# Self-attention score maxima: one instruction for the banks of two heads instead of one for each head

**Trace summary.** How to read it: one execution, slowest core, us unless ns; L and a number is a source line. 1 busy time by engine, 2 the same in 40 slices (tenths; PEclk the granted TensorE clock), 3 DMA queues, 4 the chain that set the end, 5 groups by cost and what they waited for, 6 DMA issues and landing times.

```text
span 3218.5 us, 32466 instructions
## 1 busy us (share of the span) xinstructions
PE 2532.2 (79%) x11538; PEld 1680.8 (52%) x11538; DVE 1310.9 (41%) x2768; ACT 887.3 (28%) x1970; POOL 689.9 (21%) x767
## 2 busy tenths in 40 slices
PE   4887978878587539993899969899886369999934
PEld 2554545546355427782344646444555138888812
DVE  5555344542644501013556352755434313333204
ACT  0534234442242002220446222545221001111100
POOL 3321330222100030004200132010320432222270
PEclk7999989999698569996899979999987679999967
DMA  9000000000002032312000000000000314555430
GB/s 354 1 1 1 1 1 1 1 1 1 13 0 105 0 126 86 117 57 61 1 1 1 1 1 1 1 1 1 1 1 1 128 55 173 200 200 194 159 103 28
DMA packets 65153, 175.15 MB, mean 54 GB/s; under 512 B 6657, under 2 KB 45697, under 8 KB 56833
## 3 DMA queue, kind: packets, MB, share of 16 engines
q0 software_dynamic: 21504, 96.49, 8.7%
q1 hardware_dynamic: 43536, 77.18, 6.7%
HBM read 123.18 MB, written 50.46 MB: 54 GB/s over the span
## 4 chain that ended last, share of the span: by engine, by line
PE 64%; DVE 12%; issue 10%; another core or an unknown queue 5%; POOL 5%; ACT 3%; DMA 1%; DVEq 0%; SPq 0%; POOLq 0%; ACTq 0%
PE PS L1923 8%; PE PS L542 8%; PE PS L933 5%; PE PS L924 5%; PE PS L1708 4%; PE PS L1722 4%; PE PS L1935 4%; PE PS L565 4%; PE PS L486 3%; PE PS L883 3%; PE PS L521 2%; PE PS L723 2%; PE PS L1841 2%; ACT arena L595 2%
## 5 line engine op out<-in xcount | busy, mean ns | idle before, releaser
L542 PE MATMUL PS<-arena 64*128 64x512 f32 (+3 forms) x1024 | 330.9, 583 | 73.3 <-ACT arena L595 62.3
L595 ACT ACTIVATE arena<-PS,arena 128x512 f32<-128x512 f32 (+3 forms) x512 | 306.4, 607 | 290.3 <-DVE arena L637 269.9
L637 DVE TENSOR_REDUCE arena<-PS 128x1 f32<-128x512 f32 (+3 forms) x512 | 276.0, 583 | 124.2 <-PE PS L548 115.1
L1923 PE MATMUL PS<-arena 128*128 128x256 f32 (+1 forms) x1152 | 257.4, 379 | 0.9 <-DVE arena L1959 0.9
L274 POOL TENSOR_TENSOR arena<-arena 128x4 f32<-128x4 f32 x53 | 55.6, 1050 | 941.7 <-DVE arena L285 373.2
L542 PEld LDWEIGHTS PS<-arena 64*128 64x128 f32 x1024 | 125.9, 192 | 220.9 <-ACT arena L595 182.3
L1923 PEld LDWEIGHTS PS<-arena 128*128 128x128 f32 (+1 forms) x1152 | 207.7, 180 | 41.5 <-issue 1.1
L817 POOL TENSOR_TENSOR arena<-arena 128x512 f32<-128x512 f32 x144 | 118.2, 826 | 474.5 <-ACT arena L790 466.9
L565 PE MATMUL PS<-arena 128*128 128x128 f32 x1280 | 184.2, 292 | 24.1 <-ACT arena L595 20.1
L1841 PE MATMUL PS<-arena 128*128 (+1 forms) x192 | 98.6, 669 | 123.7 <-issue 94.7
L565 PEld LDWEIGHTS PS<-arena 128*128 128x128 f32 x1280 | 150.2, 150 | 74.3 <-ACT arena L595 35.4
(11 more groups left out here) (333 smaller groups left out, 4031.4 us busy)
## 6 DMA issues: line engine op xcount, KB each, us to landing
arena<-e SPq DMA_DIRECT2D x8, 2048.0 KB, 8.6
arena<-slots SPq DMA_DIRECT2D x56, 256.0 KB, 2.7
yslots<-arena POOLq DMA_DIRECT2D x56, 256.0 KB, 7.8
slots<-zeros SPq DMA_DIRECT2D x1, 12288.0 KB, 40.3
slots<-zeros SPq DMA_DIRECT2D x1, 5120.0 KB, 35.6
arena<-w3a SPq DMA_DIRECT2D x1, 4106.0 KB, 13.2
arena<-w3b SPq DMA_DIRECT2D x1, 3593.0 KB, 21.2
arena<-slots SPq DMA_DIRECT2D x8, 384.0 KB, 8.9
```

What stands on the lines that cost most here:

```text
L542: ins = nc.tensor.matmul(PS[:, hh, 0:w], q[:, t * P:(t + 1) * P], k[:, 0:w], start=True, stop=not cfg["causal"])
L595: nc.scalar.activation(PRB[m % 6][:, 0:w], PS[:, hh, 0:w], ACT.Exp, bias=nmax[:, m:m + 1], accum_out=rsum[:, col:col + 1]).then_inc(s["pro ...
L637: nc.vector.tensor_reduce(nmax[:, m:m + 1], PS[:, hh, 0:w], AX, ALU.max, negate=True).then_inc(s["nmax"], 1)
L1923: ins = nc.tensor.matmul(PS[0:n, 2 * c + up, 0:BN], wbuf3[i][:, off:off + n], xsT3[i][:, k, :], start=k == 0, stop=k == KC - 1)
```

**Old kernel.**

| | value |
|---|---|
| median of 3 runs | 3217.32 us (3217.18 to 3218.46) |
| time of the profiled execution | 3220.28 us |
| its span | 3218.5 us |
| granted TensorE clock, mean | 0.882 |
| TensorE matmul busy | 2532.2 us (79%) |
| VectorE busy | 1310.9 us (41%) |
| ScalarE busy | 887.3 us (28%) |
| chain that ended last | TensorE 64%, VectorE 12%, issue 10% |
| score maxima (line 637), 512 instructions | 276.0 us busy, 124.2 us idle ahead |
| exponentials (line 595), 512 instructions | 306.4 us busy, 290.3 us idle ahead, 269.9 of it for line 637 |

**Computes.**

```python
# layer 0, H = 16, D = 16
att = jnp.einsum('bhqd,bhkd->bhqk', q, k) * scale
causal = jnp.tril(jnp.ones((T, T), bool))
att = jnp.where(causal[None, None], att, -jnp.inf)
y = jnp.einsum('bhqk,bhkd->bhqd', jax.nn.softmax(att, axis=-1), v)
...
# layer 3, H = 16, D = 32
a = jax.nn.softmax(jnp.einsum('bhsd,bhtd->bhst', q, k) * D ** (-0.5), axis=-1)
if causal:
    s, t = (a.shape[-2], a.shape[-1])
    mask = (jnp.arange(t)[None, :] > jnp.arange(s)[:, None]).astype(a.dtype)
    a = a * mask
o = jnp.einsum('bhst,bhtd->bhsd', a, v)
```

**Change tried.** The helper `top(n, hh)` now waits until the scores of heads hh and hh + 1 are both there, reduces the two banks in one instruction (128 x 2 x w in, 128 x 2 out), and adds 2 to `nmax`. It is called for heads 0 and 2 in place of all four. Nothing else is changed: TensorE, ScalarE and the order of VectorE's other work are as before.

```diff
--- before.py
+++ after.py
@@ -631,11 +631,12 @@
             ring, at_step = ring_of(cfg)
 
             def top(n, hh):
                 w = widths(STEPS[n][1], cfg["causal"])[1]
                 m = n * 4 + hh
-                v.wait_ge(s["scores"], tally(cfg, it, "scores", m + 1))
-                nc.vector.tensor_reduce(nmax[:, m:m + 1], PS[:, hh, 0:w], AX, ALU.max, negate=True
-                                        ).then_inc(s["nmax"], 1)
+                v.wait_ge(s["scores"], tally(cfg, it, "scores", m + 2))
+                nc.vector.tensor_reduce(nmax[:, m:m + 2], PS[:, hh:hh + 2, 0:w], AX, ALU.max, negate=True
+                                        ).then_inc(s["nmax"], 2)
 
             def turn(n, first, count):
                 t = STEPS[n][1]
@@ -661,14 +662,12 @@
             for n in range(len(STEPS) + 1):
                 if n < len(STEPS):
                     top(n, 0)
-                    top(n, 1)
                 if n >= 2:
                     shared_out(n - 2)
                 if n >= 1:
                     turn(n - 1, 0, 1)
                 if n < len(STEPS):
                     top(n, 2)
-                    top(n, 3)
                 if n == 0:
                     dve_project(v, s, it, cfg, "v")
                 if n >= 1:
```

**After the run.** Change in run time: +1.8%.

| | before | after |
|---|---|---|
| median | 3218.64 us (3217.18 to 3222.51, 8 runs) | 3278.23 us (3275.49 to 3284.10, 8 runs) |
| span of the profiled execution | 3218.5 us | 3279.6 us |
| mean granted clock in it | 0.882 | 0.871 |

The ratio is 1.0185 (95% interval 1.0174 to 1.0196): the change costs 60 us, 1.9%. Forecast were 3258 us and at most 3275.

A forecast was written before the change was run, and what follows sets the result against it. Neither engine is full where the change acts; a loop through three engines sets the pace. Layer 3's 25 us and layer 0's 19 us make 44 us, less a few for slack and the shorter pair: 3258 us, between 3238 and 3275.

The forecast's parts named there:

- a loop through three engines: Layer 3: maximum, exponential, next scores, turning of the probabilities, VectorE's copy, next maximum; comes round every 4.57 us.
- TensorE's clock: Whole kernel: a granted clock that falls as TensorE idles more would add to the loss; no amount given.
- Layer 0's term: Layer 0: first exponentials of pairs late by 1.2 us a group, 19 us for 16 groups; some may be absorbed.
- the 3 us taken off for slack: Off the summed 44 us: a few us for slack, as where ScalarE's copy separates pairs, and the shorter pair.
- layer 3's term: Layer 3: three of four steps of a group pass through a maximum, 16 groups x 3 x 0.53 = 25 us.
- The parts 0.27, 0.40 and 0.53: Layer 0: lateness in us of a pair's first exponential at w = 256, 384 and 512.
- The strongest way to the other side: Late exponentials fall into slack, loop keeps 4.57 us, about 3215 us; chances: faster by over 0.2% 0.03, within 0.2% 0.04.

**Why the prediction was wrong.**

In what follows a pair is two neighbouring heads, a step the four heads of one query tile, and a group four such steps, which in layer 0 work on w = 128, 256, 384 and 512 keys and in layer 3 on 512 each. A step is measured from the exponential of its third head to that of the next step, and called at full clock where TensorE's granted clock was full both in the kernel before and in the one compared.

**The main cause.** The change makes the first exponential of each pair wait until the second bank's maximum is taken too, and that exponential lies on the loop that paces the self-attentions. With all 512 single maxima kept, but announced to ScalarE only with the second of a pair, the kernel took 3280.73 us against 3278.23 us for the merged instruction and 3218 us before. The exponentials waited 336.5 us for maxima in that run and 335.4 us in the changed kernel, before 269.9 us. The longer steps make up 47 of the 61 us between the two profiled executions. The width of the instruction, its two banks and the number of instructions have no part in it that shows. Where the late exponential is off the loop, nothing is lost: with only heads 0 and 1 merged the full-clock steps of layer 3 kept their length.

**Direction, mechanism and duration were right.** The forecast said: VectorE is not full (41% busy), its maximum stands in a loop through three engines, and the first maximum of a pair comes 0.53 us later while the pair ends only 0.07 us sooner. Measured: 1218 ns for the merged maximum against 683 ns, loops of layer 3 longer by 0.53 to 0.54 us, and 0.06 us saved. The Trainium skill, "Perfetto Trace Analysis", section "Optimizing Scalar/DVE Operations", says that grouping operations can help if the engine is saturated, and that breaking instructions up can help where an unsaturated engine causes bubbles on others. The traces agree: VectorE was 41% busy and gave back 16 us of busy time, and the idle time ahead of ScalarE's exponentials grew from 290.3 to 345.4 us.

**The size was wrong: 41 us forecast, 60 measured, 3 us above the top of the range.** The step that failed is the sum: it put TensorE's clock at nothing, and that term is worked out at about 14 us. Layer 0's term was 4 us too small, the 3 us taken off for slack did not come, and layer 3's term came out by luck.

- *The clock was left out of the sum.* The forecast named it as a risk, with no amount. In the profiled executions the lengthening of the steps at full clock accounts for 47 of 61 us; the other 14 are left over. TensorE's time at half clock grew by 55 us over the whole kernel (mean of the executions), and 12 executions of the unchanged kernel give 0.26 us of time for each such us: 14 us. The agreement is better than the price deserves: in the two profiled executions themselves half-clock time differs by 85 us (848 against 763), for which the same price gives 22 us, not 14. That the clock costs time was tested by adding matmuls of no use in TensorE's gaps: no full-clock step changed, the half-clock time in the self-attentions fell from 130 to 75 us, and the changed kernel fell from 3278 to 3267 us, the kernel before from 3215 to 3207 us. The share of the change that is the clock's is worked out, not shown: with those matmuls in both kernels the distance stayed at 60 us. Half-clock time fell in both, so the clock still told them apart, and no run held it full in both.
- *Layer 3: three maxima of a group were counted, four became critical.* The chain of waits that ended last passed the maxima of three of the four steps before, and a step that isn't on the chain was taken as free. In the changed kernel the chain passes four: the first step of a group is 0.36 us longer too. Forecast 25 us; 24.5 us measured, by luck: the fourth step took 4 us more, and the first group of each self-attention, where VectorE has other work in between, gave back 3 us.
- *Layer 0: 1.2 us a group were forecast, 1.46 us came.* The parts 0.27, 0.40 and 0.53 were the lateness from the doubled width alone; the steps show 0.27, 0.53 and 0.66. The extra 0.13 us at w = 384 and 512 is how much later the maximum itself starts behind the mask matmuls (0.40 us after the first of them began instead of 0.27). About 0.06 us of it is the wait for the second bank's scores: with single maxima of which the first waited for both banks, those steps were 0.06 us longer and the kernel took 3226 us. Why the merged instruction starts another 0.07 us later stays open. 19 us were forecast, 22.7 us measured. The forecast took off a few us for slack, as where ScalarE's copy separates the pairs, and little was absorbed there: merging heads 2 and 3 alone made ScalarE wait 0.39 us right behind that copy, and cost 17.5 us in layer 0's full-clock steps.

**What the two halves of the change cost.** Merging only heads 0 and 1 cost 32 us, and of the 19 us in its full-clock steps 18 lie in layer 0; merging only heads 2 and 3 cost 66 us, as much as the whole change. The two don't add up because in layer 0 they lengthen two nearly equal paths.

**The strongest way to the other side didn't come.** It was that the late exponentials would fall into slack opened by shorter pairs and fewer semaphore counts. The pairs gave 0.06 us against 0.53 us of lateness, and the loop of layer 3 went from 4.57 to 5.11 us.

**What to carry to other kernels.**

Merging two instructions of a producer saves their fixed part once and delays the first result by the length of the second; if the engine isn't full and its first result is what the next engine waits for, that is a plain loss, of the delay times the rounds of the loop. Price it by the round of the loop, at full clock, and ask of each step that is just off the chain how much slack it has, since a delay in all steps brings those in too. Then add the clock: where a change lengthens TensorE's gaps, look at the granted clock by stretch and price it from runs of one kernel that differ only in it.

**What the runs showed of the hardware.**

- Two single maxima over 512 columns, each 683 ns long in the trace, take 1.28 us from the first start to the second end. Merged they take 1.22 us. The fixed part of about 150 ns that the durations suggest is mostly hidden between neighbours; only 0.06 us of it is there to be saved.
- Matmuls of no use in TensorE's gaps made the kernel before faster, by 0.3% (ratio 0.9970, 0.9955 to 0.9985), with the granted clock of the mean execution up from 0.882 to 0.887. TensorE's granted clock goes between its two levels, which the Trainium skill, "TensorE: Matmul & The Clock Gate", section "What's actually happening", gives as 1.2 and 2.4 GHz; the traces agree in that the same 32 matmuls took 2.36 us at a granted clock of 1.00 and 4.49 us at 0.50.
- Half-clock time costs about a quarter of itself (0.26 us for each us) over the executions of the kernel before. In its profiled one TensorE is busy in 358 of the 763 us at half clock, but in 72 of the 75 us that lie inside the self-attentions, so there the price can be higher; that was not isolated.
